# Graph diffusion by a 256x256 polynomial of the adjacency instead of three passes over the rows

### What does this kernel compute?

```python
h = x @ W + b                          # 256 x 512
adj[row, col] = 1.0; adj[col, row] = 1.0
adj = adj + eye(256)
adj = adj / maximum(adj.sum(axis=1, keepdims=True), 1.0)
out = diffusion_weights[0] * h
cur = h
for i in range(3):
    cur = adj @ cur
    out = out + diffusion_weights[i + 1] * cur
gnn = relu(out)
...
mix = gamma_layer_norm(linear_attention(x), gamma)
x = x + gnn + mix                      # in the kernel: xb = relu(diffused) + mixed
x = x + experts(layer_norm(x))         # logits, positions, up, down
```

### What does the change do?

The weighted sum of powers is formed as one matrix by Horner's scheme: two products of `linked` with a 256x256 matrix (`adjacent`), each followed by a scaling and addition on DVE and by a split into high and low parts on ACT and DVE. The matrix is then applied to the rows once, in three products (high by high, high by low, low by high). The rows are scaled by the degree first, and ACT scales the result by 1/degree and takes the relu. The row tile 1 of `h` and its addition of the bias move behind the transposes of the counts; the `attention_weights` of this stretch move behind the diffusion, and all `idle_turns` ahead of the first logits are gone. One `attention_weights` moves behind the experts. The declarations of the new semaphores are left out below.

```diff
@@ -138,8 +138,10 @@
         both_hi = sb("both_hi", [P, 2, T * D], f32r)
         both_lo = sb("both_lo", [P, 2, T * D], f32r)
         high = [b[:, i, t * D:(t + 1) * D] for b in (both_hi, both_lo) for i in range(2) for t in range(T)]
-        cur_hi = both_hi[:, :, :].rearrange("p i (t n) -> p i t n", t=T)
-        cur_lo = both_lo[:, :, :].rearrange("p i (t n) -> p i t n", t=T)
+        node_hi = both_hi[:, 0, :].rearrange("p (t n) -> p t n", t=T)
+        node_lo = both_lo[:, 0, :].rearrange("p (t n) -> p t n", t=T)
+        power_hi = both_hi[:, 1, :].rearrange("p (i t n) -> p i t n", i=2, t=T)
+        power_lo = both_lo[:, 1, :].rearrange("p (i t n) -> p i t n", i=2, t=T)
         diffused = sb("diffused", [P, T, D])
         b_down1 = diffused[0:EXPERTS[1], 0, :]
         mixed = v
...
@@ -147,6 +149,9 @@
         countT = sb("countT", [P, T, N])
         linked = sb("linked", [P, T, N], f32r)
         far = sb("far", [P, T, N])
+        power = far
+        linear = diffused[:, 1, :].rearrange("p (t n) -> p t n", t=T)
+        unit = diffused[:, 0, 0:P]
         iota_i = far[:, 0, :].bitcast(i32)
         edges_i = far[:, 1, 0:2 * ET].bitcast(i32).rearrange("p (a j) -> p a j", a=2)
         hx = sb("hx", [P, T, H, HD + 1])
...
@@ -389,12 +398,6 @@
                 for t in tiles:
                     act.wait_ge(y_ready, T * g + t + 1)
                     nc.scalar.activation(g_b[:, t, :], g_a[:, t, :], ACT.Exp).then_inc(elu_exp, 1)
-
-            def diffuse(i, banks):
-                for t in range(T):
-                    act.wait_ge(step_full, T * i + t + 1)
-                    nc.scalar.activation(cur_hi[:, (i + 1) % 2, t, :], bank[banks[t]][:, :], ACT.Copy,
-                                         scale=degree[:, t:t + 1]).then_inc(cur_rounded, 1)
 
             def gateT_part(L, b):
                 act.wait_ge(gateT_full, L + 1)
...
@@ -435,20 +438,33 @@
                 act.wait_ge(qT_full, j + 1)
                 copy(qT[:, 2 * j:2 * j + 2, :], bank[4 + j][:, :].rearrange("p (c n) -> p c n", c=2))\
                     .then_inc(qT_ready, 1)
-            for t in range(T):
-                act.wait_ge(hr_ready, t + 1)
-                copy(cur_hi[:, 0, t, :], hr[:, t, :]).then_inc(cur_rounded, 1)
-            yT_part(0, (4, 5))
             act.wait_ge(linked_ready, 2)
             copy(count[:, :, :], bank[3][:, :].rearrange("p (c n) -> p c n", c=T)).then_inc(count_ready, 1)
             act.wait_ge(degree_ready, 1)
-            diffuse(0, (2, 7))
-            diffuse(1, (3, 4))
+            for t in range(T):
+                nc.scalar.activation(power_hi[:, 0, t, :], linked[:, t, :].bitcast(f32), ACT.Copy,
+                                     scale=inverse_hi[:, t:t + 1].bitcast(f32)).then_inc(power_high, 1)
+            yT_part(0, (4, 5))
+            act.wait_ge(degree_ready, 2)
+            act.wait_ge(b_down_ready, 1)
+            for t in range(T):
+                nc.scalar.activation(linear[:, t, :], linked[:, t, :].bitcast(f32), ACT.Copy,
+                                     scale=inverse_w[:, 0, t:t + 1]).then_inc(linear_scaled, 1)
+            for t in range(T):
+                act.wait_ge(hr_ready, t + 1)
+                nc.scalar.activation(node_hi[:, t, :], hr[:, t, :], ACT.Copy, scale=degree[:, t:t + 1])\
+                    .then_inc(node_high, 1)
+            for i in range(2):
+                act.wait_ge(power_ready, i + 1)
+                copy(power_hi[:, 1 - i, :, :], power[:, :, :]).then_inc(power_high, 1)
+            for t in range(T):
+                act.wait_ge(diffused_full, t + 1)
+                nc.scalar.activation(diffused[:, t, :], bank[(2, 7)[t]][:, :], ACT.Relu,
+                                     scale=inverse[:, t:t + 1]).then_inc(diffused_ready, 1)
             xT_part(1, 4)
             act.wait_ge(wa_full, 1)
             copy(wa[:, :, 0:2 * H], bank[6][:, 0:C * A2].rearrange("p (c n) -> p c n", c=C)[:, :, 0:2 * H])
-            copy(wa[:, 0:2, 2 * H:A2], bank[6][:, 0:C * A2].rearrange("p (c n) -> p c n", c=C)[:, 0:2, 2 * H:A2])\
-                .then_inc(wa_ready, 1)
+            copy(wa[:, 0, 2 * H:A2], bank[6][:, 2 * H:A2]).then_inc(wa_ready, 1)
             def weight_high(w, c, slot):
                 act.wait_ge(*arrived(w.unit(c)))
                 copy(high[slot], w.at(c)).then_inc(w_high, 1)
...
@@ -487,13 +503,14 @@
                         nc.scalar.activation(logit[:, s, hh, :], half((0, 6)[j % 2], h), ACT.Identity,
                                              bias=al[:, s, hh:hh + 1]).then_inc(z_ready, 1)
 
-            act.wait_ge(step_full, 6)
+            act.wait_ge(diffused_full, 2)
             for c in range(C):
                 weight_high(Weight("gat1"), c, c)
             for c in range(C):
                 weight_high(Weight("q1"), c, 4 + c)
             act.wait_ge(wa_full, 2)
-            copy(wa[:, 3, 2 * H:A2], bank[7][:, 3 * A2 + 2 * H:4 * A2]).then_inc(wa_ready, 1)
+            copy(wa[:, 1:4:2, 2 * H:A2], bank[7][:, 0:C * A2].rearrange("p (c n) -> p c n", c=C)[:, 1:4:2, 2 * H:A2])\
+                .then_inc(wa_ready, 1)
             xT_part(2, 4)
             for t in range(T):
                 act.wait_ge(xT_ready[t], 3)
...
@@ -878,8 +895,6 @@
 
             hidden_rows(0)
             context(6)
-            hidden_rows(1)
-            dve.wait_ge(countT_ready, 2)
             go(V.tensor_scalar(far[:, :, :], countT[:, :, :], 1.0, None, ALU.min))
             settle()
             dve.wait_ge(count_full, 1)
...
@@ -894,39 +909,55 @@
             settle()
             go(V.tensor_scalar(degree[:, :], degree[:, :], 1.0, None, ALU.max))
             settle()
-            V.reciprocal(degree[:, :], degree[:, :]).then_inc(degree_ready, 1)
+            go(V.reciprocal(inverse[:, :], degree[:, :]))
+            settle()
+            V.tensor_copy(inverse_hi[:, :], inverse[:, :]).then_inc(degree_ready, 1)
+            V.tensor_scalar(inverse_w[:, 0, :], inverse[:, :], diffusion[:, 2:3], None, ALU.mult)                .then_inc(degree_ready, 1)
+            go(V.tensor_scalar(inverse_w[:, 1, :], inverse[:, :], diffusion[:, 3:4], None, ALU.mult))
+            dve.wait_ge(degree_ready, 1)
+            go(V.tensor_tensor(inverse_rest[:, :], inverse[:, :], inverse_hi[:, :].bitcast(f32), ALU.subtract))
+            settle()
+            for t in range(T):
+                V.tensor_scalar(power_lo[:, 0, t, :], linked[:, t, :].bitcast(f32), inverse_rest[:, t:t + 1], None,
+                                ALU.mult).then_inc(power_low, 1)
+            hidden_rows(1)
             dve.wait_ge(b_down_ready, 1)
-            for t in range(T):
-                dve.wait_ge(cur_rounded, t + 1)
-                V.tensor_tensor(cur_lo[:, 0, t, :], hr[:, t, :], cur_hi[:, 0, t, :].bitcast(f32), ALU.subtract)\
-                    .then_inc(cur_ready, 1)
-            for t in range(T):
-                go(V.tensor_scalar(diffused[:, t, :], hr[:, t, :], diffusion[:, 0:1], None, ALU.mult))
-            dve.wait_ge(degree_ready, 1)
-            for i in range(STEPS):
-                go(V.tensor_scalar(degree_w[:, i, :], degree[:, :], diffusion[:, i + 1:i + 2], None, ALU.mult))
-            STEPB = ((2, 7), (3, 4), (2, 7))
-
-            def diffuse(i):
-                settle()
-                for t in range(T):
-                    src = bank[STEPB[i][t]][:, :]
-                    if i < STEPS - 1:
-                        dve.wait_ge(cur_rounded, T * (i + 1) + t + 1)
-                        V.scalar_tensor_tensor(cur_lo[:, (i + 1) % 2, t, :], src, degree[:, t:t + 1],
-                                               cur_hi[:, (i + 1) % 2, t, :].bitcast(f32), ALU.mult, ALU.subtract)\
-                            .then_inc(cur_ready, 1)
-                for t in range(T):
-                    add_step(i, t)
-
-            def add_step(i, t):
-                dve.wait_ge(step_full, T * i + t + 1)
-                V.scalar_tensor_tensor(diffused[:, t, :], bank[STEPB[i][t]][:, :], degree_w[:, i, t:t + 1],
-                                       diffused[:, t, :], ALU.mult, ALU.add).then_inc(step_read, 1)
-
-            def mixture(t):
+            go(V.tensor_scalar(unit, ident[:, :], diffusion[:, 0:1], None, ALU.mult))
+            for t in range(T):
+                block = linear[:, t, t * P:(t + 1) * P]
+                dve.wait_ge(linear_scaled, t + 1)
+                go(V.scalar_tensor_tensor(block, ident[:, :], diffusion[:, 1:2], block, ALU.mult, ALU.add))
+
+            def node_remainder(t):
+                dve.wait_ge(node_high, t + 1)
+                V.scalar_tensor_tensor(node_lo[:, t, :], hr[:, t, :], degree[:, t:t + 1], node_hi[:, t, :].bitcast(f32),
+                                       ALU.mult, ALU.subtract).then_inc(node_low, 1)
+
+            def power_remainder(i):
+                dve.wait_ge(power_high, 2 + i + 1)
```

(128 more changed lines are left out.)

### What did one profiled run look like?

One profiled execution on the slowest core, in us unless ns is written; L12 is line 12 of the kernel. 1 busy time (PEld: TensorE's weight loads), 2 busy tenths in 40 slices (PEclk: granted clock), 3 DMA queues, 4 the chain that ended last, 5 costly groups with the idle time before them and its releaser, 6 DMA issues.

```text
span 213.0 us, 2961 instructions
## 1 busy us (share of the span) xinstructions
PE 204.7 (96%) x1026; PEld 145.3 (68%) x1026; DVE 148.2 (70%) x433; ACT 72.7 (34%) x164; POOL 14.7 (7%) x32
## 2 busy tenths in 40 slices
PE   6999999999999999999999999999888999999994
PEld 5578555666579989854467788789684464588741
DVE  3699999959899361367575767989973688946302
ACT  2664955314220111162030158970155302104200
POOL 5100010000111100000141000000110002110000
PEclk9999999999999999999999799999999999999999
DMA  6998799985060410047000000000009200000002
GB/s 202 345 379 300 208 332 419 413 333 205 2 197 5 141 56 0 0 145 252 0 0 3 2 0 0 0 3 0 0 1 287 109 0 0 2 3 0 0 0 98
DMA packets 8957, 23.65 MB, mean 111 GB/s; under 512 B 2408, under 2 KB 2408, under 8 KB 8944
## 3 DMA queue, kind: packets, MB, share of 16 engines
q1 hardware_dynamic: 8656, 23.42, 31.0%
q10 hardware_dynamic: 288, 0.07, 0.1%
HBM read 22.95 MB, written 0.52 MB: 110 GB/s over the span
## 4 chain that ended last, share of the span: by engine, by line
PE 83%; DVE 11%; issue 1%; DMA 1%; ACT 1%; POOL 1%; DVEq 0%; POOLq 0%
PE bank L1236 12%; PE bank L1329 10%; PE bank L1341 10%; PE bank L1210 9%; PE bank L1248 7%; PE bank L1286 7%; PE bank L1402 3%; PE bank L1385 3%; PE bank L1292 3%; PE bank L1353 2%; PE bank L1293 2%; PE bank L1354 2%; PE bank L1355 2%; PE bank L1224 2%; PE bank L1277 2%
## 5 line engine op out<-in xcount | busy, mean ns | idle before, releaser
L1236 PE MATMUL bank<-raw,xT 128*128 128x512 f32 x56 | 25.6, 596 | 0.3 <-ACT xT L346 0.3
L1329 PE MATMUL bank<-xT,raw 128*128 128x256 f32 x96 | 22.6, 385 | 0.0
L1341 PE MATMUL bank<-raw,ring 128*128 128x512 f32 x48 | 21.2, 594 | 0.0
L1385 PE MATMUL bank<-iota_bf 128*128 128x256 bf16 x126 | 18.7, 298 | 1.6 <-DVE iota_bf L797 1.6
L1329 PEld LDWEIGHTS bank<-xT,raw 128*128 128x128 f32 x96 | 17.6, 190 | 2.4
L317 POOL TENSOR_TENSOR rstd<-veps,minus_half 128x1 f32<-128x1 f32 x14 | 8.5, 609 | 149.2 <-DVE veps L594 125.4
L825 DVE TENSOR_SCALAR ring<-iota_bf,edges,radix 128x128 bf16<-128x128 bf16 x64 | 17.5, 309 | 0.0
L1236 PEld LDWEIGHTS bank<-raw,xT 128*128 128x128 f32 x56 | 10.0, 190 | 10.3 <-issue 9.6
L1385 PEld LDWEIGHTS bank<-iota_bf 128*128 128x128 bf16 x126 | 13.5, 112 | 5.1 <-DVE iota_bf L797 1.6
L1341 PEld LDWEIGHTS bank<-raw,ring 128*128 128x128 f32 x48 | 9.0, 190 | 10.5 <-issue 10.4
L1248 PE MATMUL bank<-xT,raw 128*128 128x256 f32 x64 | 14.7, 381 | 0.0
(11 more groups left out here) (268 smaller groups left out, 382.9 us busy)
## 6 DMA issues: line engine op xcount, KB each, us to landing
raw<-in_up SPq DMA_DIRECT2D x6, 512.0 KB, 9.6
raw<-in_down SPq DMA_DIRECT2D x6, 512.0 KB, 13.8
raw<-in_q SPq DMA_DIRECT2D x4, 512.0 KB, 4.9
raw<-in_k SPq DMA_DIRECT2D x4, 512.0 KB, 5.8
raw<-in_v SPq DMA_DIRECT2D x4, 512.0 KB, 7.4
raw<-in_out SPq DMA_DIRECT2D x4, 512.0 KB, 5.2
raw<-in_gat SPq DMA_DIRECT2D x4, 512.0 KB, 10.0
raw<-in_gnn SPq DMA_DIRECT2D x2, 512.0 KB, 11.6
```

Of the source, the lines that this page charges most:

```text
L1236: ins = mm(bank[banks[t]][:, :], xT_at(c, t), w.at(c), start=c == 0, stop=c == C - 1)
L1329: ins = mm(half(m // 2, m % 2), w.at(c, m * P, (m + 1) * P), xT_at(c), start=c == 0, stop=c == C - 1)
L1341: ins = mm(dst, hid[:, m, cols], w.at(m), start=m == 0 and not opened, stop=m == k - 1)
L1385: mm(half(b, 0), iota_bf[:, 0:P], iota_bf[:, :], start=True, stop=True)
```

### What were the times without the change?

| what | value |
|---|---|
| time, median of 3 runs | 213.24 us (213.17 to 214.54) |
| the profiled execution | 214.89 us, its span 213.0 us |
| PE busy, of the span | 204.7 us (96%) |
| DVE busy | 148.2 us (70%) |
| ACT busy | 72.7 us (34%) |
| chain that ended last: PE, DVE | 83%, 11% |
| mean granted TensorE clock | 0.99 |

### What was expected?

DVE was taken to pace the stretch before the experts, TensorE the later stages. Gaining 4.7 us on DVE and giving back 0.7 us left 4.1 us less, 209.2 us; clock risk raised it to 210.0 us, range 208.3 to 214.8 us.

### Faster or slower?

Slower: a run takes 1.6% more time than it did.

The changed kernel takes 216.80 us (median of 4 runs, 216.38 to 217.71) against 213.21 us (213.17 to 214.54) before: a ratio of 1.0159, 95% interval 1.0105 to 1.0213, so it is slower by 1.1 to 2.1%. The profiled execution took 217.21 us with a span of 215.5 us.

A forecast was written before the change was run, and what follows sets the result against it.

The forecast's parts named there:

- That DVE sets the pace before the experts and drops work: Before the experts, DVE drops the weighted additions (2.24 us) and normalizes tile 1 at about 65.9 us, 4.7 us earlier.
- That the second attention projection ends at 58.9 us and the matrix is applied by 61.8 us: In the diffusion, the second projection (3.45 us) ends at 58.9 us as before; the matrix is applied by 61.8 us.
- That the attention weights between the transposes take a little back, and that the first expert product starts near 70.5 us, 4.1 us earlier: Behind the diffusion, TensorE takes back 0.7 us; the first expert product starts near 70.5 us instead of 74.6 us.
- That the clock holds in the likeliest case: Between diffusion and experts, TensorE's clock does not fall despite missing idle turns; a fall was given nearly an even chance.
- That a fall would last from 66 to 78 us, cost 6 us and give 215.5 us: Rival, nearly even chance: weights, transposes, logits and first expert products run at half speed, costing about 6 us.

### Why was the prediction wrong?

The main cause of the measured outcome, 216.80 us against 213.21 us before, is TensorE's clock: without the idle turns (matmuls whose results nobody reads) it fell to half in the stretch of narrow products behind the diffusion, from 64.5 us to 81.6 us, and this cost more than the new form of the diffusion gained. With 27 idle turns put back in that stretch and nothing else changed, the clock stayed at 1.00 and the kernel took 210.83 us instead of 216.80 us. The kernel before, with only its 38 idle turns of the stretch removed, went from 213.3 us (its runs at full clock) to 218.95 us; 3.9 us of that arose in the stretch, and the rest goes with a fall near 120 us, of a kind that some runs of the untouched kernel have as well.

- **That DVE sets the pace before the experts and drops work: right, with a gain that was put too high.** It was forecast that the removed weighted additions let DVE normalize the second tile at about 65.9 us, 4.7 us earlier. It did so at 66.69 us (70.65 us before), 4.0 us earlier. A wait of 0.44 us for GpSimd's root stands right before it; it was no term of the forecast.
- **That the second attention projection ends at 58.9 us and the matrix is applied by 61.8 us: right.** The trace has 59.10 and 62.00 us. TensorE waits 0.75 us for the low part of the first Horner step, between the projections, and this is contained in these times.
- **That the attention weights between the transposes take a little back, and that the first expert product starts near 70.5 us, 4.1 us earlier: too hopeful even at full clock.** With 27 idle turns in the stretch it starts at 72.03 us, 2.4 us earlier than before (74.43 us). With only the 17 turns that lie in TensorE's wait, and the clock at 1.00 up to 71.3 us, it starts at 71.57 us, 2.9 us earlier. So this term of the sum was 1.2 us too large; the time with 27 turns, 210.83 us, is 1.6 us above the forecast sum of 209.2 us.
- **That the clock holds in the likeliest case: this step failed.** The fall was named, with nearly even chances, and then averaged into 210.0 us, just above the sum. The range ended at 214.8 us, below the 215.5 us that the forecast itself gave for such a fall, and only 0.10 was put on a loss of over 1%; with a nearly even chance of the fall these do not go together. By the mean clocks of its four runs, 0.959 to 0.968, every run of the changed kernel spent some 14 to 18 us at half speed (an estimate: twice what the clock lacks to 1, of the span). The evidence stood in the trace before: of each 1.57 us behind the diffusion 0.77 us were idle turns, and elsewhere the clock had fallen, at 116.5 us, after some 2.5 us of small products without them. Once the turns were gone, TensorE had five groups of narrow products, a wait and eight transposes between the diffusion and the logits, and nothing else; the forecast listed this and still let the clock hold. The Trainium skill, TensorE: Matmul & The Clock Gate, section "What's actually happening", says that a monitor sets the array's clock by how busy the engine has lately been, and names two states, full and half rate. The levels agree with the trace, 1.00 and 0.50; but from 62.0 to 64.5 us of this kernel TensorE was 100% busy by the profile, and the clock fell all the same.
- **That a fall would last from 66 to 78 us, cost 6 us and give 215.5 us: the mechanism was right and the sizes were off.** It lasted 17.1 us and not 12 us: it began 1.5 us earlier and ended 3.6 us later, since the expert products started only at 75.53 us and ran at half speed for 6 us more. The kernel with 27 idle turns is 6.0 us faster, and its turns take 1.1 us of the path themselves, so the fall cost more than the forecast 6 us. That the forecast for this case still lies within 1.3 us of the measured 216.80 us is in part luck.

A gain of over 1% was forecast as the likeliest outcome; the measured time is above the whole range.

### What carries over to other kernels?

When a change removes or shortens a wait, look at what filled it. Instructions whose result nobody reads may be what keeps TensorE's clock, and here the narrow products (of 16 columns up to the fall) did not replace them, though the profile calls the engine busy. Before judging such a change, compare the granted clock of the stretch in both traces. If it fell, put the filler back into the waits first and, if the fall only moves, between the groups on the path: 1.1 us of it took the profiled span from 211.7 to 209.1 us here, and the spread of the four times from 3.5 us to 0.8 us. And when a fall is one of the rivals, list what TensorE does in the stretch, forecast the one case or the other and not a time between them, and let the range hold both.

### What did the runs show of the hardware that was not expected?

- The clock can fall while TensorE is busy: at 64.5 us, in the third group of eight products of 16 columns in a row, and ahead of the wait. Nor did every wait bring one: in the kernel before TensorE sat idle for 1.47 us before 155 us, at 1.00 throughout, while without the idle turns of the stretch the clock fell at 62.7 us, in a wait of 1.38 us behind a group of narrow products.
- The clock's return is not prompt: 6 us after dense expert products began it was still at 0.50 in the changed kernel; with 17 idle turns it returned 3.1 us after they began (71.57 to 74.7 us), and in the kernel before without its idle turns 2.7 us after (76.98 to 79.7 us).
- Whether a fall comes can differ from run to run of one kernel. The kernel before took 213.14 to 213.49 us at mean clocks of 0.997 to 1.000 and 214.73 to 215.28 us at 0.989 to 0.992, and the changed kernel with 17 idle turns in the wait spread over 3.5 us. The Trainium skill, TensorE: Matmul & The Clock Gate, section "What's actually happening", says of the activity window that "it doesn't reset when your kernel starts"; the spread agrees with that, though no run here varied the start.
- The gain of the form and the cost of the falls do not add up: the form is worth 2.5 us at full clock (213.3 to 210.83 us), and with the idle turns gone from both kernels the first 32 expert products end at 85.50 us with it and at 85.33 us without it.
